# First-pass score jobs in one PSUM bank each, in a ring of three, with four score banks and jobs placed by estimated work

**Profiler page.** One profiled execution on the slowest core, in us unless ns is written; L12 is line 12 of the kernel. 1 busy time (PEld: TensorE's weight loads), 2 busy tenths in 40 slices (PEclk: granted clock), 3 DMA queues, 4 the chain that ended last, 5 costly groups with the idle time before them and its releaser, 6 DMA issues. The chain is left out here.

```text
span 2872.3 us, 55854 instructions
## 1 busy us (share of the span) xinstructions
PE 2606.1 (91%) x23558; PEld 1303.4 (45%) x23558; DVE 1793.1 (62%) x2821; ACT 1383.9 (48%) x2524; POOL 630.5 (22%) x1309
## 2 busy tenths in 40 slices
PE   7768999899999989999998999999998569999996
PEld 4334344444534444453444345343433446666665
DVE  5577777777777777867777777778783223222112
ACT  3314655566565556655665665556567113233221
POOL 4331221222122122213211230321123101102112
PEclk9869999999999999999999999999999769999998
DMA  4920200110010011002001100210000230002000
GB/s 123 207 64 9 38 12 2 30 34 2 14 37 16 2 27 37 2 6 42 19 2 24 41 2 2 42 23 2 9 1 1 72 103 15 8 8 74 1 15 15
DMA packets 116750, 85.00 MB, mean 30 GB/s; under 512 B 64463, under 2 KB 111923, under 8 KB 116499
## 3 DMA queue, kind: packets, MB, share of 16 engines
q1 hardware_dynamic: 116498, 81.43, 12.4%
HBM read 54.06 MB, written 26.90 MB: 28 GB/s over the span
## 5 line engine op out<-in xcount | busy, mean ns | idle before, releaser
L837 ACT ACTIVATE pr<-st_ps 128x512 f32<-128x512 f32 x2048 | 1095.5, 597 | 738.6 <-PE st_ps L756 406.0
L916 DVE TENSOR_REDUCE mx<-sc_ps 128x1 f32<-128x1024 f32 x1024 | 1236.4, 1221 | 312.0 <-PE sc_ps L694 204.4
L887 POOL COPY pw<-pr 32x128 f32<-32x128 f32 (+2 forms) x1136 | 454.5, 400 | 1583.0 <-ACT pr L837 1523.8
L756 PE MATMUL st_ps<-qs,ks 102*128 102x512 bf16 (+7 forms) x2432 | 643.5, 352 | 96.5 <-ACT pr L837 69.7
L685 PE MATMUL sc_ps<-ks,qs 102*128 102x512 bf16 (+7 forms) x2432 | 629.5, 354 | 14.5 <-DVE mx L916 7.1
L775 PE MATMUL o_ps<-pr,vs 128*17 128x512 f32 (+9 forms) x5120 | 574.5, 521 | 0.1
L756 PEld LDWEIGHTS st_ps<-qs,ks 102*128 102x128 bf16 (+1 forms) x2432 | 172.4, 98 | 540.4 <-ACT pr L837 372.6
L685 PEld LDWEIGHTS sc_ps<-ks,qs 102*128 102x128 bf16 (+1 forms) x2432 | 227.7, 99 | 246.8 <-DVE mx L916 35.7
L694 PEld LDWEIGHTS sc_ps<-ident,bt 128*32 128x32 f32 x6016 | 194.9, 109 | 189.5 <-issue 189.2
L694 PE MATMUL sc_ps<-ident,bt 128*32 128x32 f32 (+3 forms) x6016 | 263.7, 244 | 0.0
L1274 PE MATMUL hp_ps<-x1t,w1s 128*128 128x512 f32 x512 | 234.4, 612 | 20.5 <-ACT hid L1333 13.8
(11 more groups left out here) (156 smaller groups left out, 1258.0 us busy)
## 6 DMA issues: line engine op xcount, KB each, us to landing
qs<-q_parts SPq DMA_DIRECT2D x48, 256.0 KB, 4.1
ks<-k_parts SPq DMA_DIRECT2D x48, 256.0 KB
q_parts<-parts SPq DMA_DIRECT2D x32, 192.0 KB, 3.1
k_parts<-parts SPq DMA_DIRECT2D x32, 192.0 KB, 3.2
v_ones<-vst SPq DMA_DIRECT2D x8, 576.0 KB, 4.1
vs<-v_ones SPq DMA_DIRECT2D x8, 576.0 KB, 4.3
xn<-in_L_attn_hidden_states SPq DMA_DIRECT2D x8, 512.0 KB, 5.7
attended<-on SPq DMA_DIRECT2D x8, 512.0 KB, 3.8
```

What stands on the lines that cost most here:

```text
L756: mm = pe.matmul(st[:, u % RING, a - CH * c:e - CH * c], ks[0:rows, buf, h, P * kt:P * kt + P], qs[0:rows, buf, c, h, a - CH * c:e - CH * ...
L837: act.activation(pr[:, s % RING, h, :], st[:, u % RING, :], ACT.Exp).then_inc(s_exp, 1)
L887: pool.tensor_copy(pw[dst:dst + k, :, :, q // EDGE % TPC, q // P], pr[src:src + k, s % RING, :, q - CH * c:q - CH * c + EDGE]).then_inc(s_ ...
L916: dve.tensor_reduce(mx[:, TPC * h + i, half:half + 1], sc[:, j % 2, :], AX.X, ALU.max).then_inc(s_dtk, 1)
```

**Timings so far.**

| | before |
|---|---|
| time, median of 3 | 2878.72 us (2877.38 to 2885.08) |
| profiled execution | 2874.05 us, span 2872.3 us |
| granted TensorE clock, mean | 0.956 of full speed |
| PE busy | 2606.1 us, 91% |
| DVE busy | 1793.1 us, 62% |
| ACT busy | 1383.9 us, 48% |
| POOL busy | 630.5 us, 22% |

**Computes.**

```
q, k, v = heads(x @ W.T + b)              # B=2, H=16, S=2048, HD=16
idx   = clip(k_pos - q_pos, -20, 20) + 20
attn1 = einsum("bhqd,bhkd->bhqk", q, k)
attn2 = einsum("bhqd,qkd->bhqk", q, rel_k[idx])
attn  = softmax((attn1 + attn2) / sqrt(HD))
out   = einsum("bhqk,bhkd->bhqd", attn, v) + einsum("bhqk,qkd->bhqd", attn, rel_v[idx])
```

**Modification.** Each "m" job now covers 512 keys in one bank, and a "d" job 16 offsets instead of 32, in one bank, which ScalarE or VectorE empties alone, by its number. The four banks of the jobs become a ring of three, and the score ring gets the fourth. "t" jobs are halved as well. The schedule gives every step an estimated load of PE and DVE, and places each "m" job in the step of its window where the larger of the two stays lowest; a window ends before step 12 of the chunk ahead, where the maxima are turned. A step's first four jobs stand one behind each score; VectorE adds the band of a head ahead of the job behind it. The diff, cut to its core:

```diff
-LEAD = 6
+BANKS = 4
+JOB_BANKS = 3
 ORDER = [[5, 6, 7, 8, 9, 10, 0, 11, 1, 12, 2, 13, 3, 14, 4, 15],
          [0, 3, 1, 4, 2, 5, 9, 6, 10, 7, 11, 8, 12, 13, 14, 15],
          [0, 7, 1, 8, 2, 9, 3, 10, 4, 11, 5, 12, 6, 13, 14, 15],
          [11, 0, 12, 1, 13, 2, 14, 3, 15, 4, 5, 6, 7, 8, 9, 10]]
-KSTEP = 32
+KSTEP = 16
+UNITS = P // KSTEP
+BY_ACT = (0, 1, 3, 5)
+TURNS = QT // TPC
+M_ABOVE = 12
...
-    halves = lambda n: (1, 0) if n % QC == 0 else (0, 1)
-    first = lambda n: [("m", n, h, i, half) for half in halves(n) for h in range(HG) for i in range(TPC)]
-    before = [("d", 0, 0, k) for k in range(P // KSTEP)] + first(0) + [("r", 0)] + first(1)[:LEAD]
-    flow = [job for n in range(1, NCH) for job in first(n)][LEAD:]
-    steps = [[] for _ in range(STEPS)]
+
+    first = lambda n: [("m", n, h, i, kc) for h in range(HG) for i in range(TPC) for kc in range(QC)]
+    before = [("d", 0, 0, k) for k in range(UNITS)] + first(0) + [("r", 0)]
+    extra = [[] for _ in range(STEPS)]
+    pe, dve = [19] * STEPS, [0] * STEPS
     for t in range(STEPS):
         n, i = divmod(t, QT)
         g, c = divmod(n, QC)
-        steps[t] += flow[2 * t:2 * t + 2]
-        if n + 1 < NCH and i == QT - LEAD // 2:
-            steps[t].append(("r", n + 1))
+        if near(ORDER[c][i], c):
+            dve[t] += 12
         if c == 0 and g and 1 <= i <= 4:
-            steps[t].append(("w", g - 1, i - 1))
-        if c == 0 and g and i in (6, 8):
-            steps[t].append(("t", g - 1, (i - 6) // 2))
-        if c == 0 and i in (5, 7, 9, 11):
-            steps[t].append(("d", g, 1, (i - 5) // 2))
-        if c == 2 and g + 1 < B * NG and i in (2, 5, 8, 11):
-            steps[t].append(("d", g + 1, 0, (i - 2) // 3))
+            extra[t].append(("w", g - 1, i - 1))
+            pe[t], dve[t] = pe[t] + 24, dve[t] + 11
+        if c == 0 and g and i in (5, 7, 9, 11):
+            extra[t].append(("t", g - 1, (i - 5) // 2))
+            pe[t], dve[t] = pe[t] + 6, dve[t] + 7
+        new = None
+        if c == 0 and 4 <= i < M_ABOVE:
+            new = ("d", g, 1, i - 4)
+        if c == 2 and g + 1 < B * NG and 4 <= i < M_ABOVE:
+            new = ("d", g + 1, 0, i - 4)
+        if new:
+            extra[t].append(new)
+            pe[t], dve[t] = pe[t] + 10, dve[t] + (0 if new[3] in BY_ACT else 9)
+        if i == M_ABOVE and n + 1 < NCH:
+            dve[t] += 16
+    steps = [[] for _ in range(STEPS)]
+    for n in range(1, NCH):
+        a = QT * (n - 1)
+        window = range(a if n == 1 else a - QT + M_ABOVE, a + M_ABOVE)
+        counts = {t: 0 for t in window}
+        for _ in first(n):
+            t = min(window, key=lambda t: (max(pe[t] + 2, dve[t] + 6), t))
+            counts[t] += 1
+            pe[t], dve[t] = pe[t] + 2, dve[t] + 6
+        jobs = first(n)
+        for t in window:
+            steps[t] += jobs[:counts[t]]
+            jobs = jobs[counts[t]:]
+        steps[a + M_ABOVE].append(("r", n))
+    steps = [mine + more for mine, more in zip(steps, extra)]
     last = B * NG - 1
-    after = [("w", last, k) for k in range(4)] + [("t", last, k) for k in range(2)]
+    after = [("w", last, k) for k in range(TURNS)] + [("t", last, k) for k in range(TURNS)]
...
-        mx = sb("mx", [P, HG * TPC, 2], F32)
+        rcp = sb("rcp", [P, TPC, HG], F32)
+        mx = sb("mx", [P, HG * TPC, QC], F32)
...
-        st = ctx.enter_context(nc.psum_tensor("st_ps", [P, RING, CH], F32))
-        sc = ctx.enter_context(nc.psum_tensor("sc_ps", [P, 2, 2 * CH], F32))
+        st = ctx.enter_context(nc.psum_tensor("st_ps", [P, BANKS, CH], F32))
+        sc = ctx.enter_context(nc.psum_tensor("sc_ps", [P, JOB_BANKS, CH], F32))
...
-        by_act = list(itertools.accumulate(int(job[0] == "d") for job in JOBS))
-        by_dve = list(itertools.accumulate(1 for job in JOBS))
+        act_takes = lambda job: job[0] == "d" and job[3] in BY_ACT
+        by_act = list(itertools.accumulate(int(act_takes(job)) for job in JOBS))
+        by_dve = list(itertools.accumulate(int(not act_takes(job)) for job in JOBS))
...
-                    if i == QT // 2 + 1 and g:
+                    if i == QT - 1 and g:
                         store(g - 1)
-                    if i % QT == QT - 2 and step // QT + 1 < NCH:
+                    if i % QT == M_ABOVE + 1 and step // QT + 1 < NCH:
                         rows(step // QT + 1)
...
-                    mm = pe.matmul(sc[:, j % 2, w * i:w * (i + 1)], t["line"][:, P - 1 - r:2 * P - 1 - r],
-                                   tiles[:, :, r],
-                                   start=(w * i % CH == 0), stop=True, skip_group_check=True)
+                    mm = pe.matmul(sc[:, j % JOB_BANKS, w * i:w * (i + 1)], t["line"][:, P - 1 - r:2 * P - 1 - r],
+                                   tiles[:, :, r], start=(i == 0), stop=True, skip_group_check=True)
...
+                lo, hi = CH * kc, CH * (kc + 1)
+                fresh = True
+                for a, e, rows in ((lo, min(hi, q0), K_LEFT), (max(lo, q0), hi, K_RIGHT)):
+                    if e > a:
+                        mm = pe.matmul(sc[:, j % JOB_BANKS, a - lo:e - lo], qs[0:rows, buf, c, h, P * i:P * i + P],
+                                       ks[0:rows, buf, h, a:e], start=fresh, stop=True, skip_group_check=True)
+                        fresh = False
                 return mm
...
-                if j >= 2 and JOBS[j - 2][0] == "d":
-                    pe.wait_ge(s_atk, by_act[j - 2])
-                if j >= 2:
-                    pe.wait_ge(s_dtk, by_dve[j - 2])
+                if j >= JOB_BANKS:
+                    free = j - JOB_BANKS
+                    if act_takes(JOBS[free]):
+                        pe.wait_ge(s_atk, by_act[free])
+                    else:
+                        pe.wait_ge(s_dtk, by_dve[free])
...
-                if u >= RING:
-                    pe.wait_ge(s_exp, u - RING + 1)
+                if u >= BANKS:
+                    pe.wait_ge(s_exp, u - BANKS + 1)
...
-                scores(s, 0)
-                scores(s, 1)
-                if mine:
-                    whole_job(j)
-                scores(s, 2)
-                scores(s, 3)
-                if mine >= 2:
-                    whole_job(j + 1)
+                for h in range(HG):
+                    scores(s, h)
+                    if h < mine:
+                        whole_job(j + h)
                 if s:
                     sums(s - 1)
-                for i in range(2, mine):
+                for i in range(HG, mine):
...
-                    dve.tensor_reduce(mx[:, TPC * h + i, half:half + 1], sc[:, j % 2, :], AX.X, ALU.max).then_inc(s_dtk, 1)
-                    if job == ("m", n, HG - 1, TPC - 1, 0 if n % QC == 0 else 1):
+                    _, n, h, i, kc = job
+                    dve.tensor_reduce(mx[:, TPC * h + i, kc:kc + 1], bank, AX.X, ALU.max).then_inc(s_dtk, 1)
+                    if (h, i, kc) == (HG - 1, TPC - 1, QC - 1):
                         split_maxima(j)
...
-                early = steps[s][0:1]
-                if bands[s]:
-                    add_band(s, 0)
-                    add_band(s, 1)
-                for job in early:
-                    take(j)
-                    j += 1
-                if bands[s]:
-                    add_band(s, 2)
-                    add_band(s, 3)
-                for job in steps[s][1:]:
-                    take(j)
-                    j += 1
+                mine = len(steps[s])
+                for h in range(HG):
+                    if bands[s]:
+                        add_band(s, h)
+                    if h < mine:
+                        take(j + h)
+                for i in range(HG, mine):
+                    take(j + i)
+                j += mine
```

More of the change, by code:

```diff
@@ L489, in band_copies, with near_keys @@
     return out
-def near_keys(n, i, half):
+def near_keys(n, i, kc):
     qt = TPC * (n % QC) + i
@@ L499, in near_keys, with correction_moves @@
     beside = [(0, q0 - EDGE, EDGE, qt - 1, 5 * EDGE), (3, q0 + P, EDGE, qt + 1, 0)]
[L500 to L510, removed]
+    return [one for one in own + beside if CH * kc <= one[1] < CH * (kc + 1)]
+def correction_moves(bt, bank, batch, k):
+    r0 = KSTEP * k
+    flat = bank.rearrange("p (r x) -> p x r", r=KSTEP)
     src = bank.rearrange("p (r c h i) -> p c h i r", c=QC // 2, h=HG, i=TPC)
     here = QC // 2 * batch
[L513 to L516, removed]
+    own = bt[:, here:here + QC // 2, :, :, :].rearrange("p c h i x -> p (c h i) x")[:, :, EDGE + r0:EDGE + r0 + KSTEP]
+    if r0 < EDGE:
         moves = [(own[0:3 * EDGE], flat[0:3 * EDGE])]
-        n = min(half, MR - r0)
+        n = min(KSTEP, MR - r0)
         for i in range(TPC):
@@ L524, in correction_moves, with last_corner_moves @@
         return moves
[L525 to L533, removed]
+    if r0 < 3 * EDGE:
+        return [(own, flat)]
```

(103 more changed lines are left out.)

**After the run.** The kernel now needs 1.8% more time.

| | before | after |
|---|---|---|
| time, median | 2878.05 us (2875.67 to 2885.08) | 2931.36 us (2924.50 to 2934.14) |
| ratio | | 1.0178, 95% interval 1.0152 to 1.0204 |
| span of the profiled execution | 2872.3 us | 2927.4 us |
| PE busy | 2606.1 us | 2699.4 us |
| DVE busy, instructions | 1793.1 us, 2,821 | 1879.4 us, 3,909 |

What follows compares the result with a forecast made beforehand. PE's work plus coupling with ACT and DVE was taken to set attention's 3.95 us steps. Steps of 3.8 us give 77 us less, maxima 15 us back, row loads about as much less: about -75, so 2805 us, range 2735 to 2885.

Steps and rivals of the forecast that it cites:

- 0.55 us of slack in every step: Attention stage: a step takes 3.95 us against 3.4 us of PE work; the rest, 280 us over 512 steps, is coupling.
- modelled tails: Attention stage: PE's rows showing 94 to 95% busy include modelled tails, so its work was priced by starts instead.
- 0.4 us a step for the band corrections: PE's work in an attention step: an estimated 0.4 us for band corrections, within 3.4 us in all.
- added busy time: DVE in attention: 2,048 reduces of 512 take 1,390 us where 1,024 took 1,236, so 150 us more busy time.
- two engines equal: Attention stage: DVE grows to 3.4 us a step, as much as PE; steps take 3.8 us instead of 3.95, 77 us less.
- The danger that it named: Attention stage: DVE becomes the limit, 1,750 us of work needing about 1,990 us, giving 2910 us; chance of slower 0.19.
- The fourth bank: Score banks in attention: a fourth lets PE run a score further ahead, loosening the coupling; no separate size given.
- the row loads: Row loads that weight loads waited 32.5 us for: they shrink by about as much as the 15 us given back.
- the turn of the maxima: Step 12 of a chunk: PE sits through DVE's backlog, perhaps 0.5 us more in each of 31 chunks, 15 us back.

**Why the prediction was wrong.**

The forecast was 2805 us, faster, and the kernel took 2931.36 us, 53 us more than before.

**The main cause.** The surest part of the loss is the new order of work on TensorE. The change put the corrected first-pass jobs between scores: band corrections use column tiles of 32, as the sums do, and scores use the full width, so TensorE changed from column tiles to full width 1,113 times in 480 steps where it had done so 757 times. A full-width matmul started 128 ns after the last correction (median; 141 in the mean), a sum 26 ns after it (mean). The time behind corrections rose from 166 to 219 us, that behind first-pass matmuls from 495 to 515. With the corrected jobs moved back ahead of the sums, and nothing else, the time behind corrections fell to 189 us and the kernel took 2898.5 us, 33 us less. This took back 197 of the 356 added changes, so the order as a whole cost at least that.

The TensorEngine Tiling (Array Packing) page of the Trainium skill, section Tiling Modes, says that changing the tiling mode, and not just the tile, drains TensorE. This trace agrees: 128 to 141 ns against 26.

The other part is VectorE. The change cut 1,024 reduces of 1,221 ns into 2,048 of 684 ns, and VectorE was busy 86 us more in all. With each reduce shortened by 52 of its 512 elements, which brings VectorE to 20 us under its old busy time, the kernel took 2895.1 us, 36 us less. Up to 26 us of this (an estimate, at half speed) came by way of the clock: TensorE ran 20 us at 1.2 GHz in 480 steps where the changed kernel had 72 and the kernel before 51, though its waits for the band tables stayed at 35 us (37 before). So the 36 us overstate what the added work cost by itself; that share was not isolated.

With both edits the kernel took 2870.9 us, 0.33% faster than before, with VectorE 20 us lighter than there and 159 of the added changes still in place. What the rest of the change is worth, its fourth score bank with it, is therefore not settled by this run. With the corrections left out of both kernels and their reduces halved, it was worth much: 2596.9 us against 2721.0.

**The step that failed: 0.55 us of slack in every step.** The prediction priced a step's own work on TensorE at 3.4 us and called the rest of 3.95 us waiting for other engines, 280 us over 512 steps, of which it meant to win back 77. (Its own terms, four times 0.43 us and 0.9, are 2.6 us and not 2.7, which makes the slack a little larger still.) The trace of before, taken matmul by matmul, shows 105 us of such waiting in 480 steps, or 0.22 us a step: the excess of those score and first-pass matmuls that held the engine over 0.15 us longer than their columns take at full rate. The rest was work and drains: sums took 1.06 us a step (511 us over 480), not 0.9. The profile of the kernel before had said it, with TensorE 94 to 95% busy from 400 to 1,600 us; the prediction argued it away by modelled tails, which do overlap the next matmul but do not stand for idle time.

**What it left out.** The order of jobs on TensorE was treated as free. The sum has 0.4 us a step for the band corrections and no term for their new place. Measured, the time behind them was 0.35 us a step before and 0.46 after. The price lay in what stands next to what.

**VectorE: the size was right, its cost was left out.** A reduce of 512 was given 0.68 us and took 684 ns. The added busy time was put at 150 us and was 86, since neighbours overlap a little (2,048 reduces were busy for 1,326.6 us, not 1,401); the prediction had set 1,236 us with this overlap against 1,390 without it. The forecast counted it only as making two engines equal and still expected 77 us less. The danger that it named, a slower kernel at 2910 us with VectorE as the limit, came near the measured time, but partly by luck. It compared 1,990 us of VectorE's time with an attention stage of 1,960 us, and the scores alone ran from 234 to 2,229 us, 1,995 us, in the kernel before, so its own sum would have given no loss. And at least 33 us of the loss had another cause.

**The fourth bank.** It did what it was meant to: idle time ahead of TensorE's score matmuls from 400 to 2,150 us fell from 79.9 us, 56.5 of it for exps and 21.5 for the row loads, to 0. That the row loads would cost less was forecast too. But the time behind scores hardly changed, 520 to 522 us, since other waits came in their place: first-pass jobs now waited for VectorE's band tables, in 14 places for about 2.5 us, and the time ahead of the turn of the maxima grew by 10 us (20.7 where it was 10.4), against 15 forecast. Here is one such place after the change, PE's timeline at 1,202 us:

```profile
1202.02 0.39 PE L781 MATMUL st_ps<-qs,ks 105*128 105x512 bf16 x1
1204.88 0.58 PE L709 MATMUL sc_ps<-ks,qs 102*128 102x512 bf16 x1 [2.47 <-DVE bt L935]
1205.39 0.76 PE L717 MATMUL sc_ps<-ident,bt 128*32 128x64 f32 x10
1206.09 0.61 PE L781 MATMUL st_ps<-qs,ks 105*128 105x512 bf16 x1
...
1210.99 0.38 PE L781 MATMUL st_ps<-qs,ks 102*128 102x512 bf16 x1
```

After 2.5 us of idle time the same matmul takes 0.61 us, later 0.38 again: the engine runs at 1.2 and not 2.4 GHz for 6.8 us. Such stretches sum to 72 us in 480 steps, against 51 before; at half speed that is up to 10 us of the loss (an estimate). With the band tables made two steps earlier the kernel took 2915.6 us, 16 us less: time at the lower clock fell to 24 us, while 20 us less of waiting for the tables came back as 17 us more for the turned maxima.

**What stays open.** Halving the reduces in both kernels took some 50 us from the new order and about 4 from the old one, by their ratios to the kernel before. The old one then spent 109 us at the lower clock where it had spent 51. Why less work on VectorE lowered the clock there, and raised it in the new order, was not tried. So it stays open too how much of the 36 us is VectorE's added work and how much a clock that happened to fall less often. How far the extra changes between column tiles and full width come from the split at bank borders (116 more groups) and how far from the place of the jobs was not taken apart either.

**What to carry to other kernels.**

On an engine that the profile shows 95% busy, look for slack matmul by matmul before calling the rest coupling, and price an order of work by what stands beside what: column-tiled matmuls belong next to column-tiled ones. Halving a job to make it finer also doubles its fixed cost on the engine that empties it, and that can come through even where the profile says that this engine is 64% busy. When an edit gives time back, compare the time at the lower clock before calling all of it the edit's own.

**What the runs showed of the hardware.**

A band correction, a column-tiled f32 matmul, was followed by the next of its kind after 24 to 27 ns, by a column-tiled sum after 26 to 30 ns, and by a full-width bf16 matmul after 128 to 142 ns (means of the two kernels; the last has a median of 128). The way into column tiles had its price as well: a full-width matmul of 512 columns was followed by a full-width one after 215 to 218 ns and by a column-tiled one after 307 to 310 ns. Corrections and sums even ran interleaved, starting 0.06 us apart. Idle stretches of about 2.5 us ahead of the first-pass jobs were followed by 3.4 or 6.8 us at 1.2 GHz in 12 of 14 places in the changed kernel, and in 5 of 14 with its reduces shortened. Two reduces of 512 from PSUM cost 147 ns more than one of 1,024 (2 x 684 less 1,221). The VectorE: DVE Perf Modes page of the Trainium skill, in its section on the TRN2 errata, has 120 cycles besides the elements for an operation of VectorE from PSUM, 125 ns at its 0.96 GHz; the 147 ns here agree roughly, and the measured value decides.
